# Attention items in straight code, projection vectors folded into the weights, and the scan's first chunk begun in the projection

**Profile.** One profiled execution on the slowest core, in us unless ns is written; L12 is line 12 of the kernel. 1 busy time (PEld: TensorE's weight loads), 2 busy tenths in 40 slices (PEclk: granted clock), 3 DMA queues, 4 the chain that ended last, 5 costly groups with the idle time before them and its releaser, 6 DMA issues. The chain is left out here.

```text
span 3198.6 us, 44648 instructions
## 1 busy us (share of the span) xinstructions
PE 2882.5 (90%) x13148; PEld 1469.5 (46%) x13148; DVE 2607.0 (82%) x4226; ACT 1757.1 (55%) x2146; POOL 1014.1 (32%) x596
## 2 busy tenths in 40 slices
PE   5868999999999766999999999999999998859998
PEld 3523344344344233444444444444444442648887
DVE  8819999999999995898989989999999993642222
ACT  3435675675675630576767767676767777111111
POOL 3515666666666653010110101101010000344443
PEclk9889999999999885899989999999999999769999
DMA  7731442442442408355553555445554420656663
GB/s 205 183 110 54 114 114 89 123 113 82 125 112 74 118 33 107 52 75 64 84 80 49 77 72 84 68 63 76 71 85 58 63 30 29 104 131 199 199 215 104
DMA packets 212686, 310.71 MB, mean 97 GB/s; under 512 B 114109, under 2 KB 154710, under 8 KB 197996
## 3 DMA queue, kind: packets, MB, share of 16 engines
q1 hardware_dynamic: 195052, 260.22, 39.9%
q0 software_dynamic: 17408, 47.65, 6.2%
HBM read 237.34 MB, written 53.36 MB: 91 GB/s over the span
## 5 line engine op out<-in xcount | busy, mean ns | idle before, releaser
L786 DVE TENSOR_REDUCE attn_mx<-attn_pX 128x1 f32<-128x512 f32 (+1 forms) x2560 | 1306.1, 576 | 109.0 <-PE attn_pX L691 68.2
L762 ACT ACTIVATE attn_pr<-attn_pS 128x1024 f32<-128x1024 f32 x1024 | 992.1, 1021 | 485.4 <-PE attn_pS L703 484.9
L691 PE MATMUL attn_pX<-attn_ks,attn_qs 48*128 48x512 f32 (+1 forms) x2560 | 904.1, 430 | 47.8 <-DMA attn_vs<-v_d 25.1
L691 PEld LDWEIGHTS attn_pX<-attn_ks,attn_qs 48*128 48x128 f32 x2560 | 448.7, 191 | 675.5 <-DVE attn_mx L786 579.8
L1422 DVE TENSOR_TENSOR_SCAN mamba_h<-mamba_pA,mamba_hs,mamba_db 128x512 f32<-128x512 f32 x512 | 616.7, 1264 | 9.1 <-ACT mamba_pA L1129 8.9
L703 PE MATMUL attn_pS<-attn_qs,attn_ks 50*128 50x512 f32 x2048 | 594.4, 450 | 23.0 <-issue 19.5
L1025 POOL TENSOR_TENSOR mamba_db<-mamba_bq,mamba_u 128x2048 f32<-128x2048 f32 x128 | 582.3, 4549 | 60.3 <-DVE mamba_u L1383 60.3
L1291 PE MATMUL mamba_pY<-mamba_g,mamba_ident 128*128 128x512 f32 x1024 | 501.9, 636 | 105.9 <-DVE mamba_g L1433 105.7
L713 PE MATMUL attn_pO<-attn_pr,attn_vs 128*17 128x512 f32 x4096 | 550.8, 610 | 0.8 <-ACT attn_pr L762 0.7
L1129 ACT ACTIVATE mamba_pA<-mamba_dt,held_an 128x512 f32<-128x512 f32 x512 | 351.9, 690 | 289.9 <-DVE mamba_h L1422 283.8
L1291 PEld LDWEIGHTS mamba_pY<-mamba_g,mamba_ident 128*128 128x128 f32 x1024 | 195.7, 200 | 401.6 <-issue 206.0
(11 more groups left out here) (206 smaller groups left out, 2034.0 us busy)
## 6 DMA issues: line engine op xcount, KB each, us to landing
mamba_bq<-bc_d SPq DMA_DIRECT2D x64, 1024.0 KB, 5.2
attn_ks<-parts_d SPq DMA_DIRECT2D x192, 256.0 KB, 9.6
exp_w<-in_w SPq DMA_DIRECT2D x46, 1024.0 KB, 5.6
attn_vs<-v_d SPq DMA_DIRECT2D x32, 544.0 KB, 15.8
parts_d<-proj_qp SPq DMA_DIRECT2D x32, 512.0 KB, 4.0
attn_qs<-parts_d SPq DMA_DIRECT2D x192, 64.0 KB, 8.2
oraw_d<-attn_oe SPq DMA_DIRECT2D x32, 256.0 KB, 2.1
mamba_dt<-mamba_e POOLq DMA_DIRECT2D x14, 512.0 KB, 7.8
```

The source lines that it names most:

```text
L691: pe.matmul(pX[bank(s, e)][:, 0:width], QS[slot][rows, pair, qt * P:(qt + 1) * P], KS[slot][rows, pair, keys:keys + width], start=True, st ...
L762: act.activation(PR[2 * (kt % 2) + pair][:, :, :], pS[pair][:, :, :], ACT.Exp, scale=HD ** -0.5).then_inc(p_sb, 1)
L786: dve.tensor_reduce(MX[:, col, a:a + 1], pX[bank(s, e)][:, 0:width], AX.X, ALU.max).then_inc(x_max, 1)
```

**Timings so far.**

| What | Value |
|---|---|
| time, median of 3 | 3190.84 us |
| the profiled execution, its span | 3200.37 us, 3198.6 us |
| busy: PE, DVE, ACT, POOL | 2882.5, 2607.0, 1757.1, 1014.1 us |
| DVE busy from 50 to 125 us | 24.20, 24.27, 24.41 us of each 25 |
| DMA share from 50 to 125 us, by 25 us | 0.97, 0.76, 0.89 |
| DVE busy from 400 to 800 us (scan) | 394.70 us |
| DVE busy from 1600 to 2000 us (attention) | 370.43 us |
| DMA packets, those under 512 B | 212686, 114109 |

**Computes.**

```
xn = layernorm(x)
# Mamba branch: 512 inner channels, 16 states, 4 taps, low rank 64
xc, res = split(xn @ W_in)
xs  = silu(conv_b + sum_j shift(xc, j) * conv_w[:, j])
dt_r, Bm, Cm = split(xs @ W_x)            # 64, 16, 16
dt  = softplus(dt_r @ W_dt + b_dt)
h_t = exp(dt * A) * h_(t-1) + dt * Bm * xs ;  y = h_t . C_t
mamba = ((y + xs * D) * silu(res)) @ W_out
# attention branch: 16 heads of 16, then the experts
hn = layernorm(xn) * ln1_g + ln1_b
q, k, v = hn @ wq + bq, hn @ wk + bk, hn @ wv + bv
o  = softmax(q k^T / 4) v
x1 = xn + o @ wo + bo ;  ffn = x1 + expert[argmax](layernorm(x1) * ln2_g + ln2_b)
out = x + mamba + ffn
```

**Patch.**

- Projection: the variance of the normalised rows is worked out from the first variance and reciprocal root, and the second normalisation is one product by R2 on GpSimd. ln1_g multiplies the weights wq, wk and wv once; ln1_b goes through these weights into the biases, by products on TensorE ahead of the first chunk.
- Values are stored by token (one transfer a chunk) instead of by group of heads (four); attention reads its heads' part of each row.
- The first scan chunk's convolution, gate and low-rank products are made at the end of the projection; its inputs are loaded at chunk 3. The scan phase starts with the steps, and scans after the first half of them.
- Attention's items are written out one by one, without a loop.

```diff
 def phase_project(...)
                 def scale(c):
-                    pool.wait_ge(hn_raw, c + 1)
-                    pool.tensor_tensor(HN[c % 2][:, :, :], HN[c % 2][:, :, :],
-                                       G[:, :].unsqueeze(1).to_broadcast([P, TG, C]), ALU.mult).then_inc(hn_mul, 1)
-                    pool.wait_ge(hn_mul, c + 1)
-                    pool.tensor_tensor(HN[c % 2][:, :, :], HN[c % 2][:, :, :],
-                                       B[:, :].unsqueeze(1).to_broadcast([P, TG, C]), ALU.add).then_inc(hn_done, 1)
+                    pool.wait_ge(r2_done, c + 1)
+                    if c >= 2:
+                        pool.wait_ge(h_turned, KC * (c - 1))
+                    pool.tensor_tensor(HN[c % 2][:, :, :], X[c % RX][:, :, :],
+                                       R2[:, c * TG:(c + 1) * TG].unsqueeze(2).to_broadcast([P, TG, C]), ALU.mult
+                                       ).then_inc(hn_done, 1)
...
-                    for g in range(GB):
-                        sp.dma_start(v_d[b * GB + g, cb * BANK:(cb + 1) * BANK, :].rearrange("(t p) x -> p t x", p=P),
-                                     VS[c % 2][:, :, g * GH:(g + 1) * GH, :].rearrange("p t h x -> p t (h x)")
-                                     ).then_inc(v_out[c % 2], 16)
+                    sp.dma_start(v_d[b, cb * BANK:(cb + 1) * BANK, :].rearrange("(t p) x -> p t x", p=P),
+                                 VS[c % 2][:, :, :, :].rearrange("p t h x -> p t (h x)")).then_inc(v_out[c % 2], 16)
...
                 for c in range(NCH):
+                    if c == 3:
+                        sp.wait_ge(none_out, 16 * batches)
+                        sp.wait_ge(xnT_out[0], pads(0) + pads(2))
+                        load_first(0)
+                        sp.wait_ge(xnT_out[1], pads(1))
+                        load_first(1)
...
-                sp.wait_ge(wc_done, KC * TAPS)
+                sp.wait_ge(v_sb, TG * NCH + 3)
+                sp.dma_start(bc_d[0, :, :], DR[R:R + N2, :]).then_inc(xt_ld, 16)
+                sp.wait_ge(xt_ld, 48)
...
+                bias_through_weights()
                 pe.wait_ge(id_ready, 2)
                 turn(0)
-                pe.wait_ge(w_in, 16 * 8)
+                pe.wait_ge(w_ready, 2)
                 for c in range(NCH):
                     queries_keys(c)
                     if c + 1 < NCH:
                         turn(c + 1)
                     values(c)
+
+                def conv_first(j):
+                    pe.wait_ge(qk_hi, 4 * NCH + j - 1)
+                    for k in range(KC):
+                        for a in range(TAPS):
+                            mm = pe.matmul(pQ[j % 2][:, :], WC[:, k, a, j * P:(j + 1) * P], XT[0][:, k, a:a + BANK],
+                                           start=(k == 0 and a == 0), stop=(k == KC - 1 and a == TAPS - 1))
+                    mm.then_inc(qk_ps, 1)
...
+                pe.wait_ge(wc_done, KC * TAPS)
+                pe.wait_ge(xt_ld, 32)
+                for j in range(JT):
+                    conv_first(j)
+                gate_first(0, 0)
+                gate_first(1, 1)
+                pe.wait_ge(xs_ready, 2)
+                into(2, [(WX[:, j, :], XS[:, j, :]) for j in range(JT)], R + N2)
+                gate_first(3, 2)
+                gate_first(4, 3)
...
-                    for t in range(TG):
-                        ins = dve.tensor_scalar(dst[:, t, :], X[c % RX][:, t, :], mv[:, t, 0:1], r[:, t:t + 1],
+                    for t in range(TG):
+                        ins = dve.tensor_scalar(X[c % RX][:, t, :], X[c % RX][:, t, :], mv[:, t, 0:1], r[:, t:t + 1],
                                                 ALU.subtract, ALU.mult)
-                    ins.then_inc(done, 1)
+                    ins.then_inc(xn_done, 1)
+                    chain.step(dve.tensor_tensor(TMP[:, :], r, r, ALU.mult))
+                    chain.step(dve.tensor_tensor(TMP[:, :], TMP[:, :], mv[:, :, 1], ALU.mult))
+                    dve.tensor_scalar(V[:, :], TMP[:, :], EPS, None, ALU.add).then_inc(var_ready, 1)
...
+                def fold():
+                    dve.wait_ge(b_ps, 1)
+                    bq = BQK[:, :, :].rearrange("p a k -> p (a k)")
+                    dve.tensor_tensor(bq, pQ[0][:, 0:2 * KC], bq, ALU.add)
+                    dve.tensor_tensor(BV[:, :], pV[0][:, 0:C], BV[:, :], ALU.add)
+                    for k in range(KC):
+                        dve.tensor_scalar(WQK[:, :, k, :], WQK[:, :, k, :], G[:, k:k + 1], None, ALU.mult)
+                        ins = dve.tensor_scalar(WV[:, k, :], WV[:, k, :], G[:, k:k + 1], None, ALU.mult)
+                    ins.then_inc(w_ready, 1)
...
 def phase_attention(...)
         def bodies(eng, body):
-            if NI > RING:
-                with eng.Fori(0, NI // RING - 1) as i:
-                    for s in range(RING):
-                        body(i, s, 9)
-            for s in range(RING):
-                body(NI // RING - 1, s, RING - 1 - s)
+            for n in range(NI):
+                body(n // RING, n % RING, NI - 1 - n)
...
 def phase_mamba(...)
-                for j in range(JT):
-                    conv_out(X0 + j, j, 0, j)
-                for half in range(2):
-                    conv_silu(X3, half)
-                low_rank(WXU, 6, 0, 0, first=True)
                 for half in range(2):
                     for j in (2 * half, 2 * half + 1):
-                        dt_in(DT0 + j, 7 + j, 0, 0, j)
-                    soft_first(DT0 + 2 * half + 1, half)
-                act.wait_ge(lost_s, 2)
-                for half in range(2):
+                        dt_in(FIRST + j, 7 + j, 0, 0, j)
+                    soft_first(FIRST + 2 * half + 1, half)
                     soft_log(half)
-                for j in range(JT):
-                    gate_in(Z0 + j, 11 + j, 0, 0, j)
-                gate_silu(Z0 + JT - 1, 0)
...
-                for half in range(2):
-                    rounding(half)
-                for half in range(2):
-                    less_lost(half)
-                    plus_relu(half)
-                    times_x(0, 0, half, first=True)
+                def first_steps(half):
+                    rounding(half)
+                    less_lost(half)
+                    plus_relu(half)
+                    times_x(0, 0, half, first=True)
+
+                first_steps(0)
...
+                        if k == 0 and first:
+                            first_steps(1)
```

More of the change, by code:

```diff
@@ L109, in rstd_steps, with phase_project @@
     chain.step(dve.tensor_tensor(r, r, tmp, ALU.mult))
-def phase_project(nc, x, g1, b1, wq, bq, wk, bk, wv, bv, xnT_d, parts_d, v_d, mv1, rstd1, mamba_in, mamba_w, conv_w, batches):
+def phase_project(nc, x, g1, b1, wq, bq, wk, bk, wv, bv, xnT_d, parts_d, v_d, mv1, rstd1, mamba_in, mamba_w, conv_w, bc_d, first, batches):
     T, C = x.shape
@@ L126, in phase_project @@
         ST = m.sb("stats", [P, TG, 6])
-        MV = m.sb("meanvar", [P, TG, 2])
-        V, ROOT, R, TMP = (m.sb(n, [P, TG]) for n in ("var", "root", "rstd", "tmp"))
-        WC = mamba_w[0]
+        V, ROOT, TMP = (m.sb(n, [P, TG]) for n in ("var", "root", "tmp"))
+        R2 = m.sb("rstd", [P, T // P])
+        WC, WZ, WX, CBI = mamba_w[0], mamba_w[1], mamba_w[2], mamba_w[5]
+        XT, XS, E, DR, GT = first
         TAPS, DI = conv_w.shape
+        JT, R, N2 = DI // P, DR.shape[0] - bc_d.shape[1], bc_d.shape[1]
         CW = m.sb("cw", [P, TAPS, DI])
-        G = m.sb("g", [P, C])
-        B = m.sb("b", [P, C])
+        G = m.sb("g", [P, KC])
+        B = m.sb("b", [P, KC])
+        BB = m.sb("bb", [P, KC, P])
         TX = [m.sb(f"tx{s}", [P, KC, BANK]) for s in range(2)]
@@ L157, in phase_project @@
         wc_done = m.sem("wc_done")
-        hn_raw = m.sem("hn_raw")
-        hn_mul = m.sem("hn_mul")
+        r2_done = m.sem("r2_done")
+        b_ps = m.sem("b_ps")
+        w_ready = m.sem("w_ready")
         hn_done = m.sem("hn_done")
@@ L165, in phase_project @@
         xnT_out = [m.sem(f"xnT_out{s}") for s in range(2)]
-        none_ready = m.sem("none_ready")
+        xt_ld = m.sem("xt_ld")
+        xs_ready = m.sem("xs_ready")
         none_out = m.sem("none_out")
@@ L236, in _ @@
                 sp.dma_start(WV[:, :, :], wv.rearrange("(k p) n -> p k n", p=P)).then_inc(w_in, 16)
-                for dst, src in ((BV, bv), (G, g1), (B, b1)):
-                    sp.dma_start(dst[:, :], bcast_rows(src, P)).then_inc(w_in, 16)
+                sp.dma_start(BV[:, :], bcast_rows(bv, P)).then_inc(w_in, 16)
+                for dst, src in ((G, g1), (B, b1)):
+                    sp.dma_start(dst[:, :], src).then_inc(w_in, 16)
                 sp.dma_start(WC[:, :, 0, :], mamba_in[0]).then_inc(mamba_ld, 16)
@@ L324, in values, with bias_through_weights @@
                         mm.then_inc(v_ps, 1)
+                def bias_through_weights():
+                    pe.wait_ge(w_in, 16 * 8)
+                    for r in range(4):
```

(102 more changed lines are left out.)

48 lines of the change are left out of this document (24 added, 24 removed).

**Estimate beforehand.** The prediction took VectorE as the limit in the projection and its maxima as attention's pace; projection 20, seam 13 and attention 24 us sum to 57 us, so 3190.8 - 57 = 3134 us, between 3100 and 3165.

**Outcome.** New time over old: 0.9737, so faster.

The changed kernel takes 3106.39 us (median of 4 runs, 3100.91 to 3108.11); the kernel before takes 3189.81 us in 4 runs. The ratio is 0.9737, with a 95% interval of 0.9715 to 0.9758: 83.4 us less.

A forecast was written before the change was run, and what follows sets the result against it.

The forecast's parts named there:

- Attention, counted at 24 us: Attention loop: VectorE's maxima set the pace; straight code loses seven turns of 3.5 us each, 24 us.
- The projection, counted at 20 us: Projection: some 31 us less work on VectorE, the limit there, of which 20 us was counted as time.
- VectorE's relief: Projection: half the statistics (11.2 us), aggregates (3.0) and second normalisation (22.4) go, about 6 us returns; some 31 us less.
- 97% busy up to 125 us: Projection: VectorE is the limit, busy about 97% of the time up to 125 us.
- the discount: Projection: of some 31 us only 20 becomes time, with DMA engines 76 to 97% busy and first queries awaiting folded weights.
- TensorE's wait for folded weights: Projection: TensorE's first queries now wait for the folded weights; no size of its own was given.
- The seam, counted at 13 us: Between projection and scan: 14.8 us of waiting goes, perhaps 6 us comes back, an earlier first scan gives about 4 us.
- The stand of 14.8 us: Between projection and scan: TensorE's wait from last values (162.4 us) to first convolution (177.2 us) goes, 14.8 us.
- The wait for the low-rank rows: Between projection and scan: a shorter wait, for the low-rank rows to be stored, comes back at perhaps 6 us.
- 4 us for scanning after half of the steps: Start of the scan phase: the first scan waits for one half of the steps instead of both, gaining about 4 us.
- The feared stalls of straight code: Attention: instruction stalls in every item, 32 x 3.3 = 106 us for 23, giving about 3240 us; chance of slower 0.06.

**Why the forecast's direction was right and its terms were not.**

**The outcome.** The kernel gets 83.4 us faster (3189.8 to 3106.4 us). Taken one after the other, by the medians: straight attention items 35 us (alone, 3155.1 us), the projection's folding 29 us on top (3126.2 us), the first scan chunk in the projection 12 us (3114.1 us), values stored by token 8 us (3106.4 us). These runs were made on several chips; by the ratios to the kernel before, timed beside each, the four parts are 34, 33, 6 and 11 us, so the third is no firmer than 6 to 12 us, and the ratio between the second and the third is itself known to about 13 us only. The largest cause is thus the attention loop, whose six turns cost 39.7 us in the trace, and close behind it, or level with it by the ratios, VectorE's shorter work in the projection. The forecast of 3134 us, a gain of 57 us with a range from 3100 to 3165 us, had these places and the direction, and sized all three too small; the measured time lies 6 us inside the fast end of the range.

**Attention, counted at 24 us, gave 35 us in time and 39 us in the trace.** The forecast took the stand of TensorE and the wait of VectorE at a turn, 3.5 us, as the whole cost, times seven. There are six turns, and a turn cost 4.8 to 9.8 us. The step that failed is the assumption that the cost ends when TensorE starts again. Behind each of the six stands of 3.3 us its granted clock showed 0.50 (the 1.2 GHz level) for 3 to 17 us, and at that level TensorE does not feed VectorE's maxima fast enough (VectorE was busy for 6.48 of 13 us): the items with 14, 17 and 10 us of it lost 8.1, 9.8 and 6.6 us, the three with 3 us lost 4.8 to 5.3 us. With straight items all of it is gone. That it is the clock was seen by pausing TensorE for 1.5 us in the changed kernel: where the clock fell an item lost 6.4 us, where it did not, or where TensorE worked through the pause, 1.7 us. The Trainium skill, "TensorE: Matmul & The Clock Gate", section "What's actually happening", says that the clock has two such levels and that recent activity lifts it to the higher one. The traces agree as to the levels and the fall: 0.50 behind every 3.3 us stand, behind two of six stands of 1.5 us, and never behind a busy pause. How late the clock rose again differed from 3 to 17 us behind much the same stand.

**The projection, counted at 20 us, gave 35 us in the trace.** Two terms failed. The first is VectorE's relief, counted at 31 us: its busy time fell by 40.4 us (135.6 to 95.2 us). The forecast left out that VectorE's 32 subtractions for queries and keys would get shorter as well, from 1155 to 928 ns each, 7 us in all. GpSimd has one product a chunk to make there instead of two, and before the change four of these subtractions took 6.79 us while GpSimd's two products ran, and 0.69 us each with GpSimd idle. (Its "97% busy up to 125 us" also holds from 50 us on only; in the first 50 us VectorE was busy for 37.4 us.) The second is the discount, which held that the full DMA engines and TensorE's wait for folded weights would keep back a third; some 5 of 40 us were kept back. The first queries start 4 us earlier, not later (25.7 against 29.75 us), and the DMA engines, at a share of 0.97 from 50 to 75 us in both kernels, moved 312 GB/s where they had moved 213: their share of time was no sign that they could not move more. A part of that is the values by token. With the values again stored by group of heads, in four transfers a chunk, the queries of two chunks started up to 17.4 us apart and the kernel took 7.7 us more. The Trainium skill, "DMA: Bandwidth & Descriptors", section "Why small descriptors are slow (HBM only)", says that each packet carries a fixed overhead of its own. This run fits that: the same bytes, in pieces of 272 instead of 1088 bytes and four times the transfers, ended the last values 7.6 us later. What then sets the pace is TensorE, busy for 24.78 of 25 us from 50 to 75 us.

**The seam, counted at 13 us, gave 15 us in the trace and 6 to 12 us in time, by other terms.** The stand of 14.8 us between the last values and the first convolution is gone, as forecast. The wait for the low-rank rows, put at 6 us, shows as at most 3.15 us, TensorE's stand where the scan phase begins. But the forecast's 4 us for scanning after half of the steps has the wrong sign: with both halves put back ahead of the scan the product behind the first unit came 4 us earlier (199.2 against 203.05 us), since ScalarE's convolution results hold up the second pair of scans anyway. Part of what makes up for it can be seen in the trace: before, two of VectorE's steps there took 5.45 and 5.42 us beside GpSimd's 5.45 us products, and they take 1.23 us each after the change, as GpSimd's two products end at 189.0 us, before them. That the seam's sum came out near the forecast is luck. Before, and then after:

```profile
234.53 5.45 POOL L1025 TENSOR_TENSOR mamba_db<-mamba_bq,mamba_u 128x2048 f32<-128x2048 f32 x1 [60.29 <-DVE mamba_u L1383]
235.61 5.45 DVE L1373 TENSOR_TENSOR mamba_dt<-mamba_dt,mamba_ln 128x1024 f32<-128x1024 f32 x1
```

```profile
200.65 1.23 DVE L1438 TENSOR_TENSOR mamba_dt<-mamba_dt,mamba_ln 128x1024 f32<-128x1024 f32 x1
```

**The feared stalls of straight code did not come:** all items but the first and the last two take 43.0 us, and TensorE shows no stand for want of instructions.

**What stays open.** The parts do not add up the same way in every order. The folding of the projection alone, with the loop left in attention, gained 26 us up to the first scan, but 9 us in time; with straight items it gained 29 to 33 us. In the trace of the folding alone the clock was at 0.50 for 75 us behind the turns and 47.7 us were lost there, in the kernel before 51 and 39.7 us. That accounts for 8 us of the missing gain in that trace; 4 us more went between the first scan and attention's first copy. Why the clock stays low longer behind some turns than behind others, and what the timed runs without a trace lost at theirs, was not settled. Straight items and folding are therefore worth 64 us together (3190 to 3126 us; 67 us by the ratio), more surely than each by itself. The traces also differ where the change does nothing: attention begins at a clock of 0.50, and its first item took 44.2 us in the changed kernel, with a mean clock of 0.95 in it, but 49.9 us, with 0.79, in the same kernel with pauses put further on. So a difference of up to 6 us between two single traces need not come from an edit.

**What to carry to other kernels.**

A loop's turn is to be priced by the distance between items, over the turn and away from it, not by the stand alone: here a stand of 3.3 us made items longer by 4.8 to 9.8 us, because TensorE's clock fell behind it. A DMA share near 1 says how long transfers took, not that no more bytes would fit; look at the size of the packets. And work put ahead of a chain gains only if the next link is ready: the scan started early and then waited for ScalarE.

**What the runs showed of the hardware that was not expected.**

- With TensorE paused six times in the changed kernel, the granted clock fell to 0.50 behind two of six idle stands of about 1.5 us and stayed at 1.00 behind the other four, in one run; the two stretches at the lower level cost 4.7 us each. The length of the stand did not tell which: TensorE stood 1.43 us ahead of item 4, where the clock fell, and 1.59 us ahead of item 8, where it did not.
- Leaving the attention loop cost nothing (43.03 us for the item behind it), while each jump back cost a stand of 3.3 us.
- VectorE's sums and products of two SBUF tiles (128x1024) took 5.4 us instead of 1.23 us beside a GpSimd product. The Trainium skill, "SBUF — State Buffer", section "Who interferes with whom", has this as a port that the two engines share, held for a whole instruction; the rows above agree: VectorE's sum starts 1.08 us behind GpSimd's product and ends 1.08 us behind it.
